# Turning one tile's activations by VectorE blocks and SBUF-to-SBUF DMAs instead of TensorE

## The diff under test

The last tile's rows (stage ln_out, 3) and its residual (stage x3_turn, 3) no longer go through TensorE and PSUM. In round 34, right after x2_tok, SyncE issues 16 DMAs from SBUF to SBUF, each exchanging 32-partition blocks (32 partitions of 8 runs of 128 bytes). In round 38 VectorE waits for them and transposes within 32x32 blocks, half by half, into the buffer merged[0]; x2_hi, x2_lo and x2 read from there. The residual goes the other way: VectorE transposes blocks in round 51, SyncE issues 16 DMAs into x1_tok, and the last phase's sum waits for those in place of a copy by ScalarE, which is gone. To give the exchange its rounds, the front of the tile from x_in to x2_tok stands three rounds sooner: x_in in 27 (was 30), x_in_lo in 28, l1a and h1 in 29, l0 and x1_copy in 30, l1b and s in 31, stats in 32, centre in 33, x2_tok in 34. ln_out and x2_hi stay in round 38, x2_lo and x2 in 39. The stages lora_a, lora_t and lora_b stay in rounds 27, 28, 29, and stand ahead of the front's stages of the same round.

```diff
--- before.py
+++ after.py
@@ -60,11 +60,11 @@
     def put(at, name, arg):
         extra.setdefault(at, []).append((name, arg))
 
-    def put_front(tile, first):
+    def put_front(tile, first, turned=8):
 
         for name, at in (("x_in", 0), ("x_in_lo", 1), ("l1a", 2), ("h1", 2), ("h1_lo", 3), ("l0", 3), ("x1_copy", 3),
-                         ("l1b", 4), ("s", 4), ("stats", 5), ("centre", 6), ("x2_tok", 7), ("ln_out", 8), ("x2_hi", 8),
-                         ("x2_lo", 9), ("x2", 9)):
+                         ("l1b", 4), ("s", 4), ("stats", 5), ("centre", 6), ("x2_tok", 7), ("ln_out", turned), ("x2_hi", turned),
+                         ("x2_lo", turned + 1), ("x2", turned + 1)):
             put(first + at, name, tile)
 
     def put_lora_sum(at, batch, piece):
@@ -91,10 +91,10 @@
         put(at, "w_hi", (1, piece))
         put(at + 1, "w_lo", (1, piece))
     put_front(2, 14)
-    put_front(3, 30)
+    put_front(3, 27, 11)
     for n, piece in enumerate(("wi_0", "wi_1", "wo_0", "wo_1")):
         put_lora_sum(43 + 2 * n, 1, piece)
-    put(52, "x3_turn", 3)
+    put(51, "x3_turn", 3)
     for ph, (layer, tile) in enumerate(PHASES):
         if layer == 3:
             put(CHUNKS * ph + CHUNKS + LAG, "out", tile)
@@ -120,7 +120,7 @@
                "w_lora", "x3_turn")
 
 
-BY_BLOCKS = {("x_in", 2), ("x_in", 3), ("out", 0), ("out", 1), ("out", 2)}
+BY_BLOCKS = {("x_in", 2), ("x_in", 3), ("out", 0), ("out", 1), ("out", 2), ("ln_out", 3), ("x3_turn", 3)}
 LAST = len(PHASES) - 1
 BLOCK = 32
 PAIR_NO = {stage: n for n, stage in enumerate(s for s in PLAN if s[0] in PAIR_STAGES and s not in BY_BLOCKS)}
@@ -307,7 +307,8 @@
         res_full = sem("res_full")
         x3_hi, x3_lo = sem("x3_hi"), sem("x3_lo")
         out_copied = sem("out_copied")
-        x3_copied = sem("x3_copied")
+        x2_moved, x2_turned = sem("x2_moved"), sem("x2_turned")
+        x3_turned, x3_moved = sem("x3_turned"), sem("x3_moved")
         out_turned = sem("out_turned")
 
 
@@ -373,6 +374,26 @@
             return flat.rearrange("p (j n) -> p j n", j=CHUNKS // 2)
 
         QUARTERS = P // BLOCK
+        MOVES = 16 * QUARTERS * QUARTERS
+
+        def token_block(tok, q, a):
+
+            return tok.rearrange("p i (k a c) -> p a (i k) c", k=K, c=BLOCK)[q * BLOCK:(q + 1) * BLOCK, a]
+
+        def feature_block(t, a, q):
+
+            blocks = x_tok[:, (t + 1) % 2].rearrange("p i d -> p (i d)").rearrange("p (q n c) -> p q n c", q=QUARTERS, c=BLOCK)
+            return blocks[a * BLOCK:(a + 1) * BLOCK, q]
+
+        def x2_blocks(t, k):
+
+            blocks = x_tok[:, (t + 1) % 2].rearrange("p i d -> p (i d)")
+            return blocks.rearrange("p (q i k c) -> p k i q c", q=QUARTERS, k=K, c=BLOCK)[:, k]
+
+        def by_quarters(chunk):
+
+            return chunk.rearrange("p (i q c) -> p i q c", q=QUARTERS, c=BLOCK)
+
 
         def x_turned(t, k):
 
@@ -385,6 +406,13 @@
         def as_blocks(tok):
 
             return tok.rearrange("p i d -> p (i d)").rearrange("p (k b c) -> p k b c", k=K, c=BLOCK)
+
+        def x2_source(t, k):
+
+            if ("ln_out", t) in BY_BLOCKS:
+                return merged[:, 0, k * TOKENS:(k + 1) * TOKENS]
+            return pair(("ln_out", t))[:, k * TOKENS:(k + 1) * TOKENS]
+
 
         def wait_bank(engine, stage, half):
 
@@ -435,7 +463,7 @@
             elif name == "w_lora":
                 pe.wait_ge(summed, MERGED.index(arg) + 1)
             else:
-                pe.wait_ge(x3_copied, 2)
+                assert False, stage
 
         def as_rows(vector):
 
@@ -616,6 +644,18 @@
                     load_piece(PIECE_NO[(1, "fc2_1")])
                 elif name == "ln_out" and arg + 2 < TILES:
                     load_x(arg + 2)
+                elif stage == ("x2_tok", 3):
+
+                    sp.wait_ge(x2_tok_full, BLK * (arg + 1))
+                    for a in range(QUARTERS):
+                        for q in range(QUARTERS):
+                            sp.dma_start(feature_block(arg, a, q), token_block(x_tok[:, arg % 2], q, a)).then_inc(x2_moved, 16)
+                elif name == "x3_turn":
+
+                    sp.wait_ge(x3_turned, K)
+                    for a in range(QUARTERS):
+                        for q in range(QUARTERS):
+                            sp.dma_start(token_block(x1_tok[:], q, a), feature_block(arg, a, q)).then_inc(x3_moved, 16)
                 elif stage == ("lora_b", 0):
                     load_lora(1)
                 elif name == "out":
@@ -779,14 +819,6 @@
                             if (i, k) == (BLK - 1, 0):
                                 last.then_inc(half_full, 1)
                     last.then_inc(pair_full, 1)
-                elif name == "x3_turn":
-                    for i in range(BLK):
-                        for k in range(K):
-                            pe.wait_ge(res_full, K * phase_of[(2, arg)] + k + 1)
-                            last = turn(dst[:, i * D + k * P:i * D + (k + 1) * P], res[:, arg % RES_SLOTS, k, i * P:(i + 1) * P])
-                        if i == BLK // 2 - 1:
-                            last.then_inc(half_full, 1)
-                    last.then_inc(pair_full, 1)
                 elif name == "up":
                     ph, j = divmod(arg, CHUNKS)
                     layer, t = PHASES[ph]
@@ -876,7 +908,7 @@
 
             for stage in PLAN:
                 name, arg = stage
-                if name in PAIR_STAGES and name not in ("x_in", "w_plain", "w_fold", "l0", "l1a", "l1b", "ln_out", "w_lora", "out"):
+                if name in PAIR_STAGES and name not in ("x3_turn", "x_in", "w_plain", "w_fold", "l0", "l1a", "l1b", "ln_out", "w_lora", "out"):
                     source = pair(stage)
                     act.wait_ge(pair_full, PAIR_NO[stage] + 1)
                 if name == "b0":
@@ -963,8 +995,11 @@
                     b, s = arg // PER_BATCH, arg % RES_SLOTS
                     act.wait_ge(bias_ready, (K + 1) * (b + 1))
                     for k in range(K):
-                        wait_bank(act, ("ln_out", arg), k)
-                        fn(res_hi[:, s, k], pair(("ln_out", arg))[:, k * TOKENS:(k + 1) * TOKENS], ACT.Identity,
+                        if ("ln_out", arg) in BY_BLOCKS:
+                            act.wait_ge(x2_turned, k + 1)
+                        else:
+                            wait_bank(act, ("ln_out", arg), k)
+                        fn(res_hi[:, s, k], x2_source(arg, k), ACT.Identity,
                            bias=bias_of(b, "b0_beta", k)).then_inc(x2_hi, 1)
                 elif name == "x2":
                     b, s = arg // PER_BATCH, arg % RES_SLOTS
@@ -973,7 +1008,7 @@
                         act.wait_ge(out_turned, K * (out_before(arg - RES_SLOTS) + 1))
                     for k in range(K):
                         act.wait_ge(x2_lo, K * arg + k + 1)
-                        fn(res[:, s, k], pair(("ln_out", arg))[:, k * TOKENS:(k + 1) * TOKENS], ACT.Identity,
+                        fn(res[:, s, k], x2_source(arg, k), ACT.Identity,
                            bias=bias_of(b, "b0_beta", k)).then_inc(x2_full, 1)
                 elif name == "lora_a":
                     act.wait_ge(lora_loaded[arg], 16 * LORA_LOADS)
@@ -1015,13 +1050,6 @@
                     if layer == 2:
                         act.wait_ge(res_full, K * (arg + 1))
                         fn(res_hi[:, t % RES_SLOTS], res[:, t % RES_SLOTS], ACT.Copy).then_inc(x3_hi, 1)
-                elif name == "x3_turn":
-                    act.wait_ge(x2_tok_full, BLK * TILES)
-                    for half in range(2):
-                        wait_bank(act, stage, half)
-                        fn(x1_tok[:, half * BLK // 2:(half + 1) * BLK // 2],
-                           pair(stage)[:, half * TOKENS:(half + 1) * TOKENS].rearrange("p (i d) -> p i d", d=D),
-                           ACT.Copy).then_inc(x3_copied, 1)
 
 
         @block.vector
@@ -1115,11 +1143,23 @@
                         v.scalar_tensor_tensor(out=x_tok[:, arg % 2, i, :], in0=x_tok[:, arg % 2, i, :],
                                                scalar=rstd[:, i:i + 1], in1=x1_tok[:, i],
                                                op0=ALU.mult, op1=ALU.add).then_inc(x2_tok_full, 1)
+                elif stage == ("ln_out", 3):
+                    dve.wait_ge(x2_moved, MOVES)
+                    dve.wait_ge(merged_hi, MERGED.index((0, "wo_1")) + 1)
+                    dve.wait_ge(merged_lo, MERGED.index((0, "wo_1")) + 1)
+                    for k in range(K):
+                        v.transpose(by_quarters(x2_source(arg, k)), x2_blocks(arg, k)).then_inc(x2_turned, 1)
+                elif name == "x3_turn":
+
+                    dve.wait_ge(x2_full, K * (arg + 1))
+                    for k in range(K):
+                        dve.wait_ge(res_full, K * phase_of[(2, arg)] + k + 1)
+                        v.transpose(x2_blocks(arg, k), by_quarters(res[:, arg % RES_SLOTS, k])).then_inc(x3_turned, 1)
```

(5 more changed lines are left out.)

## The program it belongs to

```python
x = x + (x @ W0[i].T + b0[i])                                    # layer 0
h = relu(x @ W1[l] + b1[l]);  s = x + (h @ W2[l] + b2[l])
x = x + (s - mean(s)) * rsqrt(var(s) + eps) * gamma[l] + beta[l]  # layer 1
g = gelu(x @ fc1.T + fc1_b)                                      # 1024 wide
x = x + concat(g @ fc2.T + fc2_b, g @ experts[e].T + ex_b[e])    # layer 2
wi_, wo_ = wi and wo, each with its low-rank terms for i added
x = x + relu(x @ wi_.T) @ wo_.T                                  # layer 3
```

## Where the time went without the edit

| what | value |
|---|---|
| time, median of 3 runs | 239.66 us (239.21 to 241.45) |
| profiled execution, its time / its span | 241.37 us / 239.7 us |
| TensorE busy (matmuls) | 230.4 us, 96% of the span |
| VectorE / ScalarE / GpSimd busy | 135.1 us (56%) / 112.0 us (47%) / 35.0 us (15%) |
| chain of work that ended last | TensorE 89%, ScalarE 2%, DMA 2%, issue 2%, VectorE 2% |
| TensorE idle between 80 us and the end of the matmuls, by the waits | 0.3 us |
| VectorE subtraction of one 128x512 half of hid (L1033), mean | 694 ns |
| VectorE busy in 126 to 132 us, and in 132 to 138 us | 4.54 us and 4.54 us of 6.00 |
| granted TensorE clock of the run | 0.993 of full speed |

### Profiler output for the unedited kernel

One profiled execution on the slowest core, in us unless ns is written; L12 is line 12 of the kernel. 1 busy time (PEld: TensorE's weight loads), 2 busy tenths in 40 slices (PEclk: granted clock), 3 DMA queues, 4 the chain that ended last, 5 costly groups with the idle time before them and its releaser, 6 DMA issues.

```text
span 239.7 us, 3291 instructions
## 1 busy us (share of the span) xinstructions
PE 230.4 (96%) x1174; PEld 192.8 (80%) x1174; DVE 135.1 (56%) x220; ACT 112.0 (47%) x180; POOL 35.0 (15%) x30
## 2 busy tenths in 40 slices
PE   7599999999999999999999999999999999999994
PEld 6499888886868888888888888888888888788993
DVE  1419677747896855953747719942744482226222
ACT  2457883477555764135466542235455453222220
POOL 4121301104003443100000000100023422000000
PEclk9979999999999999999999999999999999999999
DMA  5797573644665550000050000000220000002202
GB/s 139 209 299 82 73 112 99 113 65 70 96 102 88 76 104 0 0 0 3 0 88 0 0 4 1 0 0 3 45 43 0 0 3 0 0 0 45 45 0 88
DMA packets 60465, 12.55 MB, mean 52 GB/s; under 512 B 55946, under 2 KB 59874, under 8 KB 60450
## 3 DMA queue, kind: packets, MB, share of 16 engines
q1 hardware_dynamic: 58722, 11.16, 25.6%
q10 hardware_dynamic: 1600, 1.18, 1.9%
q0 software_dynamic: 128, 0.01, 0.0%
HBM read 10.24 MB, written 2.10 MB: 51 GB/s over the span
## 4 chain that ended last, share of the span: by engine, by line
PE 89%; ACT 2%; DMA 2%; issue 2%; DVE 2%; SPq 1%; ACTq 0%
PE hid_ps L644 12%; PE hid_ps L646 12%; PE hid_ps L645 12%; PE acc L644 11%; PE acc L646 11%; PE acc L645 11%; PE pairs L649 3%; DMA b_raw<-in_L_cond_b_dram 2%; PE acc L845 2%; PE acc L846 2%; PE acc L844 2%; PE pairs L751 1%; PE pairs L752 1%; PE pairs L750 1%; PE pairs L653 1%
## 5 line engine op out<-in xcount | busy, mean ns | idle before, releaser
L1012 ACT ACTIVATE hid_hi<-hid_ps 128x512 fp32r<-128x512 f32 x32 | 19.1, 597 | 57.5 <-PE hid_ps L646 57.5
L1158 DVE SCALAR_TENSOR_TENSOR hid_lo<-hid_ps,hid_hi 128x512 fp32r<-128x512 f32 x32 | 22.0, 687 | 32.0 <-ACT hid_hi L1012 32.0
L1007 ACT ACTIVATE hid_hi<-hid_ps,bias 128x512 fp32r<-128x512 f32 x32 | 22.0, 687 | 34.1 <-PE hid_ps L646 33.8
L1033 DVE TENSOR_TENSOR hid_lo<-hid,hid_hi 128x512 fp32r<-128x512 f32 x32 | 22.2, 694 | 13.7 <-ACT hid L1010 13.6
L644 PE MATMUL acc<-hid_hi,fc_hi 128*128 128x512 f32 x64 | 25.8, 403 | 0.6 <-DVE hid_lo L1033 0.3
L644 PE MATMUL hid_ps<-res_hi,fc_hi 128*128 128x512 f32 x64 | 25.5, 399 | 0.0
L644 PE MATMUL hid_ps<-res_hi,wi_hi 128*128 128x512 f32 x64 | 25.4, 397 | 0.0
L646 PE MATMUL hid_ps<-res_hi,fc_lo 128*128 128x512 f32 x64 | 25.4, 396 | 0.0
L646 PE MATMUL hid_ps<-res_hi,wi_lo 128*128 128x512 f32 x64 | 25.4, 396 | 0.0
L646 PE MATMUL acc<-hid_hi,fc_lo 128*128 128x512 f32 x64 | 25.4, 396 | 0.0
L645 PE MATMUL hid_ps<-res_lo,fc_hi 128*128 128x512 f32 x64 | 25.3, 396 | 0.0
(11 more groups left out here) (156 smaller groups left out, 454.1 us busy)
## 6 DMA issues: line engine op xcount, KB each, us to landing
out_dram<-out_tok SPq DMA_DIRECT2D x24, 64.0 KB, 2.0
raw<-in_L_cond_fc_w_dram SPq DMA_DIRECT2D x2, 512.0 KB, 5.5
raw<-in_L_cond_wi_dram SPq DMA_DIRECT2D x16, 64.0 KB, 2.3
raw<-in_L_cond_wo_dram SPq DMA_DIRECT2D x32, 32.0 KB, 1.9
x_tok<-in_x_dram SPq DMA_DIRECT2D x16, 64.0 KB, 2.3
x_tok<-in_x_dram ACTq DMA_DIRECT2D x1, 512.0 KB, 3.6
raw<-in_L_cond_weight_dram SPq DMA_DIRECT2D x2, 256.0 KB, 2.8
raw<-in_L_cond_fc_w_dram ACTq DMA_DIRECT2D x1, 512.0 KB, 4.4
```

Source lines behind the costliest of these rows:

```text
L1007: fn(dst, hid_ps[:, arg % 2], ACT.Gelu, bias=bias_fc1(j)).then_inc(hid_hi_s, 1)
L1012: fn(dst, hid_ps[:, arg % 2], ACT.Relu).then_inc(hid_hi_s, 1)
L1033: return v.tensor_tensor(lo, whole, hi.bitcast(F32), ALU.subtract)
L1158: v.scalar_tensor_tensor(out=hid_lo[:, s], in0=hid_ps[:, arg % 2], scalar=0.0, in1=hid_hi[:, s].bitcast(F32), op0=ALU.max, op1=ALU.subtrac ...
```

## Measured

New time over old: 1.020, so slower.

The changed kernel takes 244.48 us (median of 6 runs, 242.96 to 246.29), the kernel before 239.62 us (6 runs). The ratio is 1.020, 95% interval 1.0166 to 1.0234: 4.9 us slower.

A forecast was written before the change was run, and what follows sets the result against it. The prediction took TensorE to bound the kernel: -1.74 us for removed transposes, +2.35 for a wait in round 29 and +0.5 for one at round 40 gave +1.1 us, 240.8 us, range 238.0 to 243.5.

The forecast's parts named there:

- TensorE bounds the kernel there, and each slot counts: From 80 us on TensorE hardly idles, so each matmul slot removed or gap opened moves the end by its length.
- Removed, 1.74 us: On TensorE, two groups of eight transposes fall away, 0.87 us a group, 1.74 us for both.
- The first wait, 2.35 us: Round 29: TensorE's l1a waits about 2.35 us for x_in_lo's first half, as VectorE does low-rank stages too.
- The second wait, 0.5 us: Start of round 40: sixteen issues at 0.49 us plus landing make x2_hi and x2_lo about 0.5 us late for TensorE.
- The range, up to 243.5 us: Whole kernel: 238.0 to 243.5 us around 240.8; slower by over 1% had chance 0.27.
- the side that came true: DMAs between SBUF partitions may issue or land slower than loads, each microsecond another on TensorE, up to 244 us.

## Review

### Why the prediction was wrong

The main cause of the 4.9 us: two new waits of TensorE, 2.57 us in round 29 and 2.79 us in round 40 (a round is twelve matmuls, 2.8 us), and matmuls at half clock behind the first of them, 1.61 us in the profiled run, against 1.74 us of transposes that went. The forecast of 240.8 us had the direction and both waits; the second wait was priced at 0.5 us, and the clock had no term.

- **TensorE bounds the kernel there, and each slot counts.** Right. With both waits out of the way (x_in two rounds sooner, and half of the moves left out, so that half of the blocks were stale) the kernel took 237.67 us against 239.31.
- **Removed, 1.74 us.** Right. The residual's part alone brought 0.84 us by its ratio and 0.69 by the medians, for 0.87 forecast for one group of eight transposes.
- **The first wait, 2.35 us: x_in now stands behind the low-rank stages on VectorE.** Right. The trace shows the la subtraction, x_in's transposes, the lb transpose and x_in_lo end to end from 122.76 to 128.7, and TensorE idle for 2.40 us (2.57 from start to start). With only x_in and x_in_lo put two rounds sooner, ahead of those stages, this wait was gone and the time fell from 244.48 to 241.66 us.
- **The second wait, 0.5 us. This step failed, by the price of an issue.** It was taken as 0.49 us from loads of the same 32 KB in the same runs of 128 bytes. The moves between SBUF partitions were issued every 0.66 us, so sixteen took 10.58 us in place of 7.9. From the first issue to the last landing it was 12.0 us in place of 9.9, and x2_tok ended 6.4 us before round 38 in place of 6.7. So VectorE had its data 5.7 us into round 38 in place of 3.3. The forecast had left no slack behind that point, and the 2.4 us went to TensorE: 2.79 lost in place of 0.5. With x_in two rounds sooner in both, 8 moves in place of 16 made the wait vanish, and 16 moves of half the length left it at 2.2 us.
- **No term for the clock. This step was missing.** Right behind the wait of 2.40 us the granted clock was 0.52, the 1.2 GHz level, and nine matmuls took 3.72 us in place of 2.11. The page "TensorE: Matmul & The Clock Gate" of the Trainium skill, in its section "Wait — 56ns, not 53.3ns?", has 426.7 ns from start to start for 512 columns at 1.2 GHz; by that, the trace agrees with 0.43. For full clock it has 215.7 ns, and this trace shows 0.234 us with a weight load for each matmul, so here the measurement decides. Behind the wait of 2.55 us in the same trace no matmul was slow, so a wait of this length does not always cost the clock. Over the runs the two go together. The clock was at 0.993 or less in 4 of 6 runs with both waits, in 11 of 20 with the second alone (16 moves, of full or of half length), and in 2 of 31 with neither (half of the moves, the residual's part alone, the kernel before). That a fall follows one of these waits is seen in one trace only. The only traced fall of the kernel before lies in its first 20 us, so where the clock fell in the runs without a trace stays open.
- **The range, up to 243.5 us.** The forecast did name the side that came true: moves slower to issue, "each microsecond of that is another on TensorE, up to 244 us". With the two waits as measured its own sum gives 243.3, inside the range, and the two runs at full clock took 242.96 and 243.06. It is the clock that took the median to 244.48.

"Why small descriptors are slow (HBM only)", a section of the page "DMA: Bandwidth & Descriptors" of the Trainium skill, says that transfers from SBUF to SBUF are spared the penalty of small descriptors. No run here tests that. What bounded the exchange here was the number of issues: half the runs per DMA changed the distance of the issues from 0.66 to 0.65 us, and the last landing from 2.02 to 1.86.

### What to carry to other kernels

When work is moved off the bound engine through many small DMAs on one queue, price the exchange as number of issues times the issue distance of that kind of transfer plus one landing, and leave slack beyond it; here half the DMAs removed a wait of 2.5 us and DMAs of half the length 0.3 us of it. When stages are moved sooner, lay the in-order list of each helper engine beside the new rounds, since a collision of two stages there is a wait here. And price a wait of the bound engine above its own length: 2.4 us of waiting cost 4.2 in the profiled run, clock included, and 2.55 us cost 2.8 where the clock held. Of the kernels here that do the whole work, only the one with the residual's part alone was faster than the kernel before, 238.62 us against 239.31; one that exchanges the rows as well and has no wait was not built.

### What was not expected of the hardware

- An issue on SyncE's queue for a move between SBUF partitions came every 0.65 to 0.67 us, in all nine groups of the five kernels that have them, for 32 KB and for 16 KB alike; loads of 32 KB from HBM came every 0.49 us, and stores of 64 KB from SBUF to HBM every 0.52 (8 in 4.15 us). Why the moves cost more was not found.
- A single idle stretch of 2.4 us was followed by half clock at once, after more than 80 us of dense matmuls at 1.00, and one of 2.55 us in the same execution was not. In the profiled run of the kernel before the clock fell to half some 1.5 us behind a wait of 1.92 us, in the first 20 us; the changed kernel had a wait of 1.9 us at the same place in its profiled run, at a clock of 1.00.
